# Early-fusion embedding: ring fills on ScalarE, the text power of group 0 between gathers, folds among text normalisations

### Which function is being tuned?

```python
# patches: x is (16, 3, 128, 128)
xc = concatenate([x] + [shift(x, s) for s in four_shifts], axis=1)
t = patches_of_16x16(xc)                      # (16, 64, 3840)
tn = (t - mean(t)) * rsqrt(var(t) + 1e-5) * ln_weight + ln_bias
h_img = tn @ proj_weight.T + proj_bias        # (16, 64, 192)
# text: ids are (16, 128), wte is (50257, 192)
tok = wte[ids]
Q = layernorm(tok, ln_w, ln_b) @ W_proj.T     # 8 heads of 64
V = tok @ W_val.T
trace = 0.99 * trace0 + 0.1 * einsum('bhip,bhiq->hpq', Q[..., :-2, :], V[..., 2:, :]) / (16 * 126)
h_txt = einsum('bhsp,hpq->bhsq', Q shifted by one token, trace) as rows @ W_out.T
h = concatenate([h_img, h_txt], axis=1)
h = h + attention(layernorm(h))
h = h + quantised_ffn(layernorm(h))
```

### What was edited?

The seven ring fills move from POOL to ScalarE, as a scaled copy of a broadcast column of ones, between the second and third EARLY copies. POOL computes the power of text group 0 after the twelfth gather, those of groups 1 and 2 right behind the gathers, and that of group 3 after the fills of `edge` and of the padding. On PE, EARLY transposes 2 and 3 stand ahead of the seventh `spread`, and text group 0 stands behind the sixth EARLY transpose, with ScalarE's copies in the same order. On DVE, the weighings, statistics, normalisations and folds of `pw_a` are interleaved in another order.

```diff
+        SPLIT = 6
# ScalarE
+            early_out(0)
+            early_out(1)
+            act.wait_ge(ones_ready, 1)
+            for n, (value, in_y, in_x) in enumerate(RINGS):
+                ring = mult4[:, :, in_y:WIN - in_y, in_x:WIN - in_x]
+                one = ones[:, 0:1].unsqueeze(1).unsqueeze(1).broadcast_to([128, CH, WIN - 2 * in_y, WIN - 2 * in_x])
+                nc.scalar.mul(ring, one, value).then_inc(mult_ready, 1)
+                act.wait_ge(mult_ready, n + 1)
+            for n in range(2, SPLIT):
+                early_out(n)
+            act.wait_ge(xhT_zeroed, 2)
+            text_turned(0)
+            for n in range(SPLIT, NE):
+                early_out(n)
+            for g in range(1, TT // 4):
+                text_turned(g)
# GpSimd
+            nc.gpsimd.memset(half[:, :], -0.5).then_inc(half_ready, 1)
+            def scale_text(g):
+                pool.wait_ge(ts_ready, 4 * g + 4)
+                sl = slice(4 * g, 4 * g + 4)
+                link(nc.gpsimd.tensor_scalar(tve[:, sl], tmv[:, sl, 1], EPS, None, ALU.add))
+                nc.gpsimd.tensor_tensor(trs[:, sl], tve[:, sl], half[:, 0:4], ALU.pow).then_inc(tr_ready, 1)
             for t in range(TT + 2):
...
                 pool.indirect_dma_start(tok[:, t, :], None, wte,
                                         bass.IndirectOffsetOnAxis(idx[:, t:t + 1], 0)).then_inc(ldtok[t], 16)
-            nc.gpsimd.memset(half[:, :], -0.5).then_inc(half_ready, 1)
+                if t == 11:
+                    pool.wait_ge(half_ready, 1)
+                    scale_text(0)
+            scale_text(1)
+            scale_text(2)
             link(nc.gpsimd.memset(edge[:, :], 1.0))
...
             nc.gpsimd.memset(xc[:, :, PIX:PCH * 128], 0.0).then_inc(xc_padded, 1)
-            pool.wait_ge(half_ready, 1)
-            for g in range(TT // 4):
-                pool.wait_ge(ts_ready, 4 * g + 4)
-                sl = slice(4 * g, 4 * g + 4)
-                link(nc.gpsimd.tensor_scalar(tve[:, sl], tmv[:, sl, 1], EPS, None, ALU.add))
-                nc.gpsimd.tensor_tensor(trs[:, sl], tve[:, sl], half[:, 0:4], ALU.pow).then_inc(tr_ready, 1)
-                for n in (2 * g, 2 * g + 1):
-                    if n < len(RINGS):
-                        value, in_y, in_x = RINGS[n]
-                        nc.gpsimd.memset(mult4[:, :, in_y:WIN - in_y, in_x:WIN - in_x], value).then_inc(mult_ready, 1)
-                        pool.wait_ge(mult_ready, n + 1)
+            scale_text(3)
# VectorE
-            for n in range(6):
-                weigh(n)
...
-            dve.wait_ge(xh_set, 1)
...
+            for n in range(4):
+                weigh(n)
             text_stats(0)
+            weigh(4)
+            weigh(5)
+            dve.wait_ge(xh_set, 1)
+            text_norm(0)
+            weigh(6)
             text_stats(1)
             text_weights()
-            text_norm(0)
-            weigh(6)
+            weigh(7)
             text_stats(2)
             text_norm(1)
-            weigh(7)
+            dve.wait_ge(wf_zeroed, 2)
+            dve.wait_ge(bc_read, 8)
+            fold(pw_a, wfa4, PATCH, (0,))
+            text_norm(2)
+            fold(pw_a, wfa4, PATCH, (1,))
+            weigh(8)
             text_stats(3)
-            text_norm(2)
-            weigh(8)
+            fold(pw_a, wfa4, PATCH, (2,))
             text_norm(3)
             weigh(9)
-            dve.wait_ge(wf_zeroed, 2)
-            dve.wait_ge(bc_read, 8)
-            fold(pw_a, wfa4, PATCH, (0, 1))
+            fold(pw_a, wfa4, PATCH, (3,))
             weigh(10)
-            fold(pw_a, wfa4, PATCH, (2, 3))
+            fold(pw_a, wfa4, PATCH, (4,)).then_inc(wf_ready, 1)
             weigh(11)
-            fold(pw_a, wfa4, PATCH, (4,)).then_inc(wf_ready, 1)
             patch_centre(0)
# TensorE
-            for n in range(7):
+            for n in range(6):
                 spread(n)
-            for n in range(2, NE):
+            early(2)
+            early(3)
+            spread(6)
+            for n in range(4, SPLIT):
                 early(n)
-            for g in range(TT // 4):
+            def text_group(g):
...
+            text_group(0)
+            for n in range(SPLIT, NE):
+                early(n)
+            for g in range(1, TT // 4):
+                text_group(g)
```

More of the change, by code:

```diff
@@ L426, in _, with early_out @@
             norm_rows(act, 1)
-            for n, (what, src, dst) in enumerate(EARLY):
+            def early_out(n):
+                what, src, dst = EARLY[n]
                 act.wait_ge(wt_mm, n + 1)
@@ L437, in _, with text_turned @@
                     nc.scalar.copy(dst, bank[n % 2][0:parts, 0:cols]).then_inc(wt_evac, 1)
-            act.wait_ge(xhT_zeroed, 2)
-            for g in range(TT // 4):
+            def text_turned(g):
                 for k, (dst, parts) in enumerate(((xhT_a, DA), (xhT_b, DB + 1))):
@@ L1185, in _ @@
                                            start=(t == 0), stop=(t == TT - 1))
-            ins.then_inc(c_mm, 1)
+                if g == TT // 4 - 1:
+                    ins.then_inc(c_mm, 1)
+            text_group(0)
[3 more added lines that the diff above has]
+                text_group(g)
             def text_rows(p):
```

### What does the profiler show before the change?

One profiled execution on the slowest core, in us unless ns is written; L12 is line 12 of the kernel. 1 busy time (PEld: TensorE's weight loads), 2 busy tenths in 40 slices (PEclk: granted clock), 3 DMA queues, 4 the chain that ended last, 5 costly groups with the idle time before them and its releaser, 6 DMA issues.

```text
span 260.1 us, 4541 instructions
## 1 busy us (share of the span) xinstructions
PE 231.3 (89%) x1486; PEld 193.2 (74%) x1486; DVE 172.3 (66%) x510; ACT 128.2 (49%) x301; POOL 69.2 (27%) x110
## 2 busy tenths in 40 slices
PE   1658999967999999999999999999999999999741
PEld 1104777556999999778879979889799798798620
DVE  4895799999969737515466496394574764763771
ACT  1303544233754515686538466666485475664120
POOL 7778971000621301101032050050130410301340
PEclk9999999999999999999999999999999999999985
DMA  5979999500000024000000100100100101001012
GB/s 140 265 254 251 208 223 207 84 0 3 1 4 0 0 44 79 0 0 3 0 4 0 40 6 0 45 0 0 45 0 8 38 1 45 3 0 45 3 36 56
DMA packets 11448, 13.92 MB, mean 54 GB/s; under 512 B 3368, under 2 KB 9929, under 8 KB 11049
## 3 DMA queue, kind: packets, MB, share of 16 engines
q1 hardware_dynamic: 9734, 11.53, 18.9%
q0 software_dynamic: 864, 1.77, 2.9%
q10 hardware_dynamic: 834, 0.42, 0.7%
HBM read 10.53 MB, written 2.36 MB: 50 GB/s over the span
## 4 chain that ended last, share of the span: by engine, by line
PE 73%; DVE 12%; DMA 5%; SPq 3%; ACT 3%; issue 2%; DVEq 0%
PE bank L1224 24%; PE banks L1224 12%; PE bank L1126 11%; PE bank L1218 7%; DMA wout_b<-in_L_txt_W_out_dram 4%; PE bank L1404 4%; PE bank L1324 4%; PE bank L1321 3%; DVE wf_a L785 3%; PE bank L1414 3%; SPq L346 2%; PE banks L1409 2%; DVE wf_b L785 2%; DVE junk L803 1%; PE banks L1183 1%
## 5 line engine op out<-in xcount | busy, mean ns | idle before, releaser
L1126 PE MATMUL bank<-ident,arena 128*128 128x128 f32 (+1 forms) x158 | 21.7, 276 | 4.3 <-DVE arena L810 3.2
L1224 PE MATMUL bank<-wvoT_a,arena 128*128 128x192 f32 x94 | 23.4, 330 | 0.0
L1126 PEld LDWEIGHTS bank<-ident,arena 128*128 128x128 f32 (+1 forms) x158 | 17.4, 132 | 7.6 <-issue 4.8
L1224 PE MATMUL bank<-wvoT_b,arena 65*128 65x192 f32 x94 | 23.0, 325 | 0.0
L670 POOL TENSOR_SCALAR arena<-arena 128x3 f32<-128x3 f32 x6 | 1.2, 199 | 79.4 <-DVE arena L977 79.4
L1218 PE MATMUL bank<-wfT,arena 128*128 128x192 f32 x128 | 22.0, 327 | 0.2 <-DVE wfT L901 0.2
L1218 PEld LDWEIGHTS bank<-wfT,arena 128*128 128x128 f32 x128 | 20.6, 190 | 0.3 <-issue 0.3
L1224 PE MATMUL banks<-bdk,arena 128*128 128x128 f32 x144 | 19.0, 277 | 0.9 <-ACT arena L537 0.8
L623 POOL DMA_INDIRECT rows<-in_L_txt_wte_dram,idx x18 | 17.6, 978 | 5.4 <-issue 5.4
L1224 PE MATMUL bank<-arena 128*128 128x68 f32 (+1 forms) x144 | 18.0, 279 | 0.7 <-DVE arena L929 0.7
L1224 PEld LDWEIGHTS banks<-bdk,arena 128*128 128x128 f32 x144 | 17.3, 192 | 1.4 <-issue 1.1
(11 more groups left out here) (276 smaller groups left out, 560.9 us busy)
## 6 DMA issues: line engine op xcount, KB each, us to landing
arena<-n_L_tok_proj_weight_dram SPq DMA_DIRECT2D x6, 480.0 KB, 7.0
xp<-in_x_dram SPq DMA_DIRECT2D x6, 432.0 KB, 22.0
out_dram<-rows SPq DMA_DIRECT2D x7, 192.0 KB
out_dram<-rows SPq DMA_DIRECT2D x9, 96.0 KB
xp<-in_x_dram SPq DMA_DIRECT2D x2, 408.0 KB, 21.8
rows<-arena SPq DMA_DIRECT2D x8, 96.0 KB, 3.1
wval<-in_L_txt_W_val_dram SPq DMA_DIRECT2D x1, 384.0 KB, 6.6
wp<-in_L_txt_W_proj_dram SPq DMA_DIRECT2D x1, 384.0 KB, 10.8
```

Of the source, the lines that this page charges most:

```text
L1126: return nc.tensor.transpose(dst, src, idt[lo:lo + n, lo:lo + n])
L1224: ins = nc.tensor.matmul(dst, a, b, start=(n == 0), stop=(n == len(pairs) - 1))
```

### What were the times without the change?

| what | before |
|---|---|
| median of 3 runs | 262.32 us |
| the profiled execution, its own time | 261.81 us |
| its span | 260.1 us |
| granted clock of PE, mean | 0.983 |
| PE, busy share of the span | 89% |
| DVE | 66% |
| ACT (ScalarE) | 49% |
| POOL (GpSimd) | 27% |
| GB/s moved by DMA in the slices of 6.5 us from 26.0 us | 208, 223, 207, 84, 0 |
| chain that ended last, share by engine | PE 73%, DVE 12%, DMA 5%, SPq 3%, ACT 3% |

### What did the forecast say?

Bound: PE's wait for W_out, its text groups, then DVE's folds up to the first centring. Removed 5.4 us, against 0.5 us for x and new waits: 262.32 less 4.9 gives 257.4 us, range 255.4 to 260.6.

### Faster or slower?

Faster: a run takes 1.2% less time than it did.

The changed kernel takes 258.76 us (median of 4 runs, 258.25 to 259.36) against 262.14 us of the kernel before (4 runs, 260.61 to 262.38): a ratio of 0.9876, 95% interval 0.9833 to 0.9919. That is 3.4 us or 1.2% less.

The account below looks back on a forecast made before the run.

Parts of the forecast that it names:

- the saving passes on to the end: What DVE saves before the first centring at 52.83 us should arrive at the end, since the same PE work follows.
- the holes would be covered: DVE's idle times for wp (2.03 us) and text power (2.22 us) would be filled by reordered weighings and statistics.
- The 5.4 us of removed time: On DVE before the first centring: waits of 2.03 and 2.22 us plus 1.18 us of slow first normalisation.
- the allowance of 0.5 us for x and new small waits: Set against the saving ahead of the first centring: x's landing and small new waits, 0.5 us together.
- x's end at 46 to 48 us: x's transfers were taken to end then by the page's slices, about where the centring would now start.
- the fills would cost ScalarE nothing: The ring fills would fit on ScalarE (ACT), idle 12.08 us before its third copy, at no cost.
- The slower case: Holes stay; three folds of 1.50 us before the last text normalisation delay PE by 4.5 us: 266.5 us, chance 0.06.

### Why was the prediction right, and where a size was off?

**The time and the direction were right.** The forecast was 257.4 us (255.4 to 260.6), and the kernel takes 258.76 us. The main cause of the gain is that DVE, the engine whose list leads to the first centring of the patches, no longer stands idle for the text weights (2.03 us), for the power of text group 0 (2.22 us; POOL's step ahead of a normalisation) and for PE (0.52 us), and normalises group 0 in 1.36 instead of 2.40 us; new waits of 2.93 us take part of that back. The centring starts at 49.75 instead of 52.83 us, and the 3.08 us reach the end. Two limits hold the gain there, 0.2 us apart: DVE's list with its new waits, and the load of x, the image, which lands at 49.47 us.

**That the saving passes on to the end was right.** With text group 0 put back behind all early transposes the centring came 5.75 us later and the profiled time was 5.8 us longer.

**That the holes would be covered was right, and the moves need each other for it.** PE turned text group 0 at 22.43 us, ahead of W_out, whose transposes follow at 30.10 us. With DVE's old list and all other moves kept, the kernel took 264.4 us and the centring started at 54.26 us, since POOL then waited 2.05 us for statistics between its gathers. With PE's text group 0 put back alone, the kernel took 265.2 us and DVE waited 6.89 us for PE. Leaving out either of these two makes the kernel slower than before. What DVE's new list or PE's new order would give with the power in its old place, behind the gathers, was not run.

**The 5.4 us of removed time was sized fairly.** The traces show 4.77 us of waits and 1.21 us of slow normalisation gone, 5.98 us in sum; the forecast had not counted the 0.52 us on PE.

**The step that failed in size is the allowance of 0.5 us for x and new small waits.** The new waits alone were 2.93 us: 1.61 us for PE, whose text group 1 stands behind five early transposes, and 1.32 us for POOL, whose addition took 1.37 us beside one of DVE's folds. The other half of the term, x's end at 46 to 48 us, was read off slices of 6.5 us and was too early: x landed at 50.4 us in the kernel before and at 49.47 us in the changed one. Either alone would have held the gain near what was measured. With the two new waits taken away by one exchange in DVE's list, the kernel took 259.6 us and DVE waited 1.97 us for x instead. With a tenth of x's bytes left out as well, the kernel took 258.0 us, as it did with the bytes left out and no exchange; the centring came 0.3 and 0.7 us earlier than in the changed kernel. So the missing 1.5 us of the forecast gain could not be had from DVE's list alone; x caps it. In the profiled execution luck helped: had x landed at 50.4 us again, the centring could not have moved by more than 2.4 us. Whether x lands sooner in the other executions too is not shown.

**That the fills would cost ScalarE nothing was right**: they took 6.15 us from 8.67 us, and its next copy came at 17.01 us after 2.19 us of idle time. That their leaving POOL matters is shown only in part. Beside them a normalisation takes about twice as long (2.40 us before; 2.89 against 1.25 us with the fills put back behind the power of group 2). With them put back there, the profiled execution started the centring at 49.64 us, no later; but it was the fastest of ten, and their median, 260.1 us, is 1.3 us above that of the changed kernel with intervals that overlap. Whether the fills' new place carries part of the gain stays open.

**The slower case did not come about.** It needed the holes to stay ahead of the moved folds; its time should read 266.8 us (262.32 + 4.5) and not 266.5. The last text normalisation did start later, 41.00 us against 38.86 us before. PE's text products ended at about 52.1 us, 0.3 us behind the first centred column, but PE then waited 0.77 us for DVE's next column at 57.90 us: DVE still set the pace, with little room left for the text.

### What carries over to other kernels?

When one engine's list is repacked to close its waits, look up the landing time of the next input load itself, not a slice of the bandwidth row: it caps the gain. Here the trace of the kernel before had it at 50.4 us against a start of 52.83 us, a cap of 2.4 us where a gain of 4.9 us was forecast; and the landing moved by 2 us from profile to profile (48.5 to 50.6 us), so the cap needs a margin. Count new waits as well as old ones: each instruction moved forward needs its producers moved forward too, here PE's text group and POOL's power. With PE's text group left in its old place the kernel was slower than before, and so it was with the power moved and DVE's list left. A POOL instruction put beside a DVE instruction with two inputs in on-chip memory may be held until that one ends, as the addition of 1.37 us was; beside a multiplication that reads one of PE's banks (17.79 us in the changed kernel) the same addition took 0.26 us.

### What did the runs show of the hardware?

An addition on POOL of 128x4 elements took 1.37 us beside a fold on DVE that had begun before it and 0.34 us or less without one, and a select 0.99 against 0.20 us, both ending about 0.1 us after the fold; a fill of 128x16 elements that began inside a fold took 0.11 us. The Trainium skill, in "SBUF — State Buffer" under "SBUF: two separate sides", says that a DVE instruction with two inputs in on-chip memory and a GpSimd instruction that reads there exclude each other: whichever starts first holds the shared port for the whole instruction. The traces agree: the fill reads nothing, and the other two read.

x's loads were issued from 18.13 us in the changed kernel's profile and from 20.16 us in that with the exchange in DVE's list, by the same list of SyncE, and landed at 49.47 and 50.56 us. Over the six profiles with all of x's bytes the last load landed between 48.5 and 50.6 us. A cap of this kind moves from one execution to the next, which may be why runs of one kernel spread over 1 us and more; that was only argued.

Until 29.2 us the changed kernel's matmuls with 192 columns started 0.32 us apart, from 29.8 us on 0.16 us apart, while the granted clock reads 1.00 in both stretches. The reading near the start of a program is therefore not to be taken alone; the pace of equal matmuls shows more.
